# Two feed-forward stages of a macaron transformer are entered chunk by chunk

### What does this kernel compute?

```
x: (2, 1024, 256) float32, ln = layer norm over the last axis
x = x + 0.5 * ffn0(ln(x))        # gelu(x W1' + b1) W2' + b2, 256 -> 1024 -> 256
x = x + attn0(ln(x))             # 16 heads of 16, rotary, causal softmax, Wo
x = x + 0.5 * ffn0(ln(x))        # the same weights again
x = x + 0.5 * ffn1(ln(x))        # six blocks: gelu FFN + residual, layer norm between
x = x + attn1(ln(x))             # 16 heads of 128, 4 key/value heads, causal softmax, Wo, bias
x = x + 0.5 * ffn1(ln(x))        # the same six blocks again
```

### What was edited?

The first entry loads by need (one semaphore for each chunk of x, the weights in two halves) and norms, turns and splits chunk 0 alone before step 0; chunk 1 follows from before step 0 into it, chunks 2 and 3 are normed in step 0 and turned in steps 0 and 1. The second entry norms, turns and splits chunks 0 and 1 and splits the weights (H, Y, R in the list) in the last group of the first attention, chunks 2 and 3 in steps 0 and 1. The first block of phases 0 and 1 is unrolled. To keep the FFN's buffers clear, the attention's tiles are laid out anew, and query/key buffers become four instead of three, the first of them in `xb`; the weights of phase 1 are loaded when the fifth group's tiles are done. In the second attention the loop body of VectorE begins at another item of the same cyclic order, and the take and norm of the last chunk before it are put at other items.

```diff
-        QK = [(q_own[:, :, :], k_own[:, :, :])] \
-            + [tuple(xT[:, part, :, b * SEQ:(b + 1) * SEQ] for part in range(2)) for b in range(BATCH)]
+        xT_QK = [tuple(xT[:, part, :, b * SEQ:(b + 1) * SEQ] for part in range(2)) for b in range(BATCH)]
+        QK = [(q_xb[:, :, :], k_xb[:, :, :]), xT_QK[0], (q_own[:, :, :], k_own[:, :, :]), xT_QK[1]]
...
+        BEGUN = (1, 3)
...
-                if p.k == 3 and isinstance(blk, int) and blk == 0:
+                if p.pre and isinstance(blk, int) and blk == 0:
                     for c in range(1, CHUNKS):
                         step(at(blk, c, par, kind), at(blk, c - 1, par, kind))
                     return
...
         def first_block(p, at):
-            return p.k == 3 and isinstance(at[3], int) and at[3] == 0
+            return p.pre and isinstance(at[3], int) and at[3] == 0
...
                 if opening and c == 0 and j == LAG:
                     pe.wait_ge(w_split, 4 * (p.n0 + 1))
+                    if p.k == 1:
+                        pe.wait_ge(ring_free, len(RING))
...
+                if p.k == 0 and c == 0 and j == 1:
+                    pe_transpose_chunk(pe, 1)
...
-                if p.k == 0 and prev is None and 4 <= j < 8:
+                if p.k == 0 and c == 0 and j == 2:
+                    act_affine(act, 1, 1, 0)
+                if p.k == 0 and c == 2 and 4 <= j < 8:
                     act_split_a0(act, j - 4)
...
+                    if p.k == 0:
+                        for half in (2, 3):
+                            dve.wait_ge(x_loaded[half], 16)
+                        dve.wait_ge(xn_ready, 2)
...
+                if p.k == 0 and c == 0 and j == 3:
+                    dve_low_input(dve, 1, 1)
...
         def dve_entry(dve, p):
-            if not p.pre or p.k == 3:
+            if p.k != 0:
                 return
-            s = p.s0 - CHUNKS
-            parts = dve_norm(dve, s, 0, False, 0, p.norms0 - 1, CHUNKS)
-            for part in parts[:-CHUNKS]:
+            dve.wait_ge(x_loaded[0], 16)
+            for part in dve_norm(dve, 0, 0, False, 0, 0):
                 part()
-            for c in range(CHUNKS + 1):
-                if c < CHUNKS:
-                    parts[c - CHUNKS]()
-                if c > 0:
-                    dve_low_input(dve, s + c - 1, c - 1)
+            dve.wait_ge(x_loaded[1], 16)
+            dve.wait_ge(xn_ready, 1)
+            second = dve_norm(dve, 1, 1, False, 0, 1)
+            for part in second[:-1]:
+                part()
+            dve_low_input(dve, 0, 0)
+            second[-1]()
...
-            dve=("q1 low6- inv4- inv5- max0 low7- wo0- low8- max1 low9- wo1- low10- inv6- "
-               "max2 max3 low11- w0 max4 c1- inv7- w1 max5 wo2- low0 max6 wo3- low1 k0' "
-               "k1' max7 v0' low2 low3 inv0 v1' inv1 inv2 q0' inv3 c0 low4 low5"),
+            dve=("k0 k1 max7- v0 low2- low3- inv0- v1 inv1- inv2- q0 inv3- c0- low4- low5- "
+               "q1 low6- inv4- inv5- max0 low7- wo0- low8- max1 low9- wo1- low10- inv6- "
+               "max2 max3 low11- w0 max4 c1- inv7- w1 max5 wo2- low0 max6 wo3- low1"),
...
-            return {("v", 0, 0): [lambda: dve_take(e, p, at)], ("v", 0, 1): norm[:1], ("q", 0, 1): norm[1:2],
-                    ("max", 0, 0): norm[2:3], ("max", 0, 1): norm[3:4], ("max", 0, 2): norm[4:5],
-                    ("max", 0, 3): norm[5:], ("max", 0, 7): [lambda: dve_low_input(e, s, c)]}
+            return {("max", 0, 1): [lambda: dve_take(e, p, at)], ("max", 0, 2): norm[:2], ("max", 0, 3): norm[2:4],
+                    ("max", 0, 4): norm[4:5], ("max", 0, 5): norm[5:], ("max", 0, 7): [lambda: dve_low_input(e, s, c)]}
...
+                if g == GROUPS - 3:
+                    sp.wait_ge(t_ready, T_GROUP * 5)
                     load(1, 0, xb_raw)
...
+            begin = {0: [("Y", 0)], 1: [("Y", 1)], 2: [("Y", 2), ("H", 0)], 3: [("Y", 3), ("H", 1)],
+                     4: [("Y", 4), ("H", 2)], 5: [("Y", 5), ("H", 3)], 6: [("R", 0, 0), ("R", 0, 1)],
+                     8: [("Y", 6)], 10: [("R", 1, 0), ("R", 1, 1)]}
...
             for i in range(steps + AV_LAG):
+                todo += begin.get(i - (GROUPS - 1) * len(TILE_STEPS), [])
...
+            def turn_early(c, k):
+                dst = ring(("R", c, k))
+                pe.wait_ge(xn_early, c + 1)
+                for t in range(TPC):
+                    last = nc.tensor.transpose(dst[:, t * PART:(t + 1) * PART], xn[:, t, k * PART:(k + 1) * PART],
+                                               ident[:])
+                last.then_inc(ring_ready, 1)
...
+            def high_early(c, k):
+                n, src = ring_bank(("R", c, k))
+                act.wait_ge(ring_ready, n + 1)
+                nc.scalar.activation(xT[:, 0, k, c * CHUNK:(c + 1) * CHUNK], src, ACT.Copy).then_inc(ring_high, 1)
...
+            early = dve_early_norm(dve, phase(1))
+
+            def begin_next(part):
+                if part == 0:
+                    dve.wait_ge(ring_free, RING.index(("O", 0, 3)) + 1)
+                early[part]()
+
+            def low_early(c, k):
+                _, src = ring_bank(("R", c, k))
+                dve.wait_ge(ring_high, BY_BOTH.index(("R", c, k)) + 1)
+                cols = slice(c * CHUNK, (c + 1) * CHUNK)
+                nc.vector.tensor_tensor(xT[:, 1, k, cols], src, xT[:, 0, k, cols].bitcast(f32), ALU.subtract)\
+                    .then_inc(ring_free, 1)
...
-            for t in range(CHUNKS):
-                tiles = slice(t * TPC, (t + 1) * TPC)
...
+            load_x(0)
+            sp.dma_start(ident[:], a["ident"]).then_inc(tab_loaded, 16)
+            load_first(0, w_first)
+            load_x(1)
+            sp.dma_start(b1[:], a["b1"]).then_inc(tab_loaded, 16)
+            load_first(1, w_loaded)
+            load_x(2)
+            load_x(3)
...
-                if p.pre and k != 3:
-                    x_ready(act, k)
-                    entry_high(act, p)
-                pre_posts(act, k, lambda p, s, c: act_affine(act, s, c, 0))
+                if k == 0:
+                    entry_high(act, p, (0, 1))
+                    act_affine(act, 0, 0, 0)
+                    entry_high(act, p, (2, 3))
...
-                pre_posts(pe, k, lambda p, s, c: pe_transpose_chunk(pe, s))
+                if k == 0:
+                    pe_transpose_chunk(pe, 0)
```

More of the change, by code:

```diff
@@ L72, in build @@
         xT = sb("xT", [PART, 2, KD, TOKENS], f32r)
-        xb = sb("xb", [PART, TILES, DIM])
+        xb_in = ExitStack()
+        xb = sb("xb", [PART, TILES, DIM], f32, xb_in)
+        xb_in.close()
+        q_xb = sb("q_xb", [PART, 2, SEQ], f32r)
+        k_xb = sb("k_xb", [PART, 2, SEQ], f32r)
         rb = sb("rb", [PART, TPC, DIM])
@@ L99, in build @@
         wraw = sb("wraw", [PART, 2, KD * HIDDEN], f32, ffn)
-        w = [sb(f"w{p}", [PART, 2, 2, KD * HIDDEN], f32r, ffn) for p in range(2)]
+        w = [sb(f"w{p}", [PART, 2, 2, KD * HIDDEN], f32r, ffn) for p in (1, 0)][::-1]
         gel = sb("gel", [PART, 4, CHUNK], f32, ffn)
@@ L139, in build @@
         turn.close()
-        pT0_first = sb("pT0_first", [PART, P_STEPS - 1, GROUP, CHUNK], f32, att)
-        sb("past_rope", [PART, 2, CHUNK], f32, att)
-        k_own = sb("k_own", [PART, 2, SEQ], f32r, att)
+        ctxT0 = sb("ctxT0", [PART, 2, KD, SEQ], f32r, att)
+        ctx_raw = sb("ctx_raw", [PART, 2, CHUNK], f32, att)
+        ctx_n = sb("ctx_n", [PART, QT, DIM], f32, att)
+        nmx = sb("nmx", [PART, 2, PART], f32, att)
+        nmT = sb("nmT", [GROUP * QT, 2, 2, PART], f32r, att)
+        rec = sb("rec", [PART, TPC, GROUP], f32, att)
+        sb("past_w", [PART, 4 * KD * HIDDEN - 2 * KD * SEQ - 2 * CHUNK - QT * DIM - 6 * PART - TPC * GROUP], f32, att)
+        v_second = sb("v_second", [PART, QT, HEADS * VW + HD0], f32, att)
+        pT0_last = sb("pT0_last", [PART, GROUP, CHUNK], f32, att)
+        sb("past_hid", [PART, 12 * CHUNK - QT * (HEADS * VW + HD0) - GROUP * CHUNK], f32, att)
+        w_o = sb("w_o", [PART, 2, KD * DIM], f32r, att)
         att.close()
+        V_F = (v_first, v_second)
         PT0 = [pT0_first[:, n, :, :] for n in range(P_STEPS - 1)] + [pT0_last[:, :, :]]
-        QK = [(q_own[:, :, :], k_own[:, :, :])] \
-            + [tuple(xT[:, part, :, b * SEQ:(b + 1) * SEQ] for part in range(2)) for b in range(BATCH)]
+        xT_QK = [tuple(xT[:, part, :, b * SEQ:(b + 1) * SEQ] for part in range(2)) for b in range(BATCH)]
+        QK = [(q_xb[:, :, :], k_xb[:, :, :]), xT_QK[0], (q_own[:, :, :], k_own[:, :, :]), xT_QK[1]]
         qk_dram = nc.dram_tensor("qk_dram", (2, DIM, 2, TOKENS), f32, kind="Internal").ap()
@@ L151, in build @@
         y_ps = ps[:, YPS:YPS + 2, :].rearrange("p b (t e) -> p (b t) e", e=DIM)
-        in_loaded = sem("in_loaded")
+        x_loaded = [sem(f"x_loaded_{c}") for c in range(CHUNKS)]
+        tab_loaded = sem("tab_loaded")
+        rows_loaded = sem("rows_loaded")
+        w_first = sem("w_first")
```

(130 more changed lines are left out.)

67 lines of the change are left out of this document (28 added, 39 removed).

### What did one profiled run look like?

The page is one execution under the profiler, slowest core; times in us unless marked ns, Lnnn a source line. Parts: engine busy times, 40 slices in busy tenths (PEclk is TensorE's granted clock), DMA queues, the critical chain, the costliest instruction groups (busy, mean ns, idle before and its releaser), DMA issues. The chain is left out here.

```text
span 2685.4 us, 49914 instructions
## 1 busy us (share of the span) xinstructions
PE 2532.3 (94%) x16744; PEld 2112.5 (79%) x16744; DVE 1836.7 (68%) x3996; ACT 1395.0 (52%) x2456; POOL 396.2 (15%) x302
## 2 busy tenths in 40 slices
PE   3987999869999999998999999999999999999999
PEld 3874445358888888887888888888888788888888
DVE  4666777457667766776777777777777677777773
ACT  3522555645555555554655555655555555555553
POOL 2022000011122221232010010010000222212220
PEclk9997888979999999999999999999999999999999
DMA  4045323000000000000000000000000000000000
GB/s 160 0 102 126 42 40 42 2 32 32 1 32 31 0 31 31 0 21 20 1 21 1 20 20 0 20 20 0 20 31 1 32 32 1 32 31 0 31 1 32
DMA packets 18955, 73.48 MB, mean 27 GB/s; under 512 B 3328, under 2 KB 8192, under 8 KB 15616
## 3 DMA queue, kind: packets, MB, share of 16 engines
q1 hardware_dynamic: 18816, 71.78, 9.6%
HBM read 61.02 MB, written 10.49 MB: 27 GB/s over the span
## 5 line engine op out<-in xcount | busy, mean ns | idle before, releaser
L357 PEld LDWEIGHTS ps<-w,hid 128*128 128x128 f32 x5376 | 699.2, 190 | 56.2 <-DVE rb L433 14.6
L357 PE MATMUL ps<-w,hid 128*128 128x256 f32 x5376 | 719.7, 283 | 2.0 <-DVE rb L433 1.5
L326 PE MATMUL ps<-xT,w 128*128 (+1 forms) x2688 | 705.2, 398 | 0.0
L510 DVE TENSOR_TENSOR hid<-gel,hid 128x512 fp32r<-128x512 f32 x448 | 403.5, 911 | 350.4 <-ACT hid L398 342.0
L392 ACT ACTIVATE gel<-ps,b 128x512 f32<-128x512 f32 x448 | 307.0, 686 | 556.7 <-issue 545.9
L326 PEld LDWEIGHTS ps<-xT,w 128*128 128x128 f32 x2688 | 479.6, 190 | 78.7
L398 ACT ACTIVATE hid<-gel 128x512 fp32r<-128x512 f32 x448 | 272.9, 622 | 0.0
L872 PE MATMUL ps<-pT,v_sb 128*128 128x512 f32 (+3 forms) x1152 | 261.2, 357 | 1.9 <-DVE pT L996 1.9
L846 PE MATMUL ps<-k_sb,q_sb 128*128 128x512 f32 (+3 forms) x1152 | 252.9, 353 | 5.4 <-DVE q_sb L1014 5.4
L1489 DVE TENSOR_REDUCE nmx<-ps 128x1 f32<-128x512 f32 (+3 forms) x384 | 196.1, 552 | 73.8 <-PE ps L1293 51.7
L985 DVE TENSOR_REDUCE negmax<-ps 128x1 f32<-128x128 f32 (+7 forms) x256 | 192.3, 752 | 77.4 <-PE ps L849 76.0
(11 more groups left out here) (123 smaller groups left out, 2959.0 us busy)
## 6 DMA issues: line engine op xcount, KB each, us to landing
wraw<-in_wffn SPq DMA_DIRECT2D x12, 2048.0 KB, 7.7
wraw<-in_w_a SPq DMA_DIRECT2D x8, 1280.0 KB, 5.4
qk_dram<-rope_hl SPq DMA_DIRECT2D x16, 512.0 KB, 3.1
xT<-qk_dram SPq DMA_DIRECT2D x60, 128.0 KB, 6.5
xb<-in_wffn SPq DMA_DIRECT2D x2, 2048.0 KB, 14.4
q_own<-qk_dram SPq DMA_DIRECT2D x18, 128.0 KB, 5.7
k_own<-qk_dram SPq DMA_DIRECT2D x18, 128.0 KB, 7.5
x<-in_x SPq DMA_DIRECT2D x4, 512.0 KB, 5.5
```

What stands on the lines that cost most here:

```text
L326: last = nc.tensor.matmul(ps[:, HPS + j % 4, :], w[par][:, wp, 0, k * HIDDEN + j * PART:k * HIDDEN + (j + 1) * PART], xT[:, xp, k, bass.ds ...
L357: last = nc.tensor.matmul(y_ps[:, t, :], hid[:, hp, j % 4, t * PART:(t + 1) * PART], w[par][:, wp, 1, j * DIM:(j + 1) * DIM], start=j == 0 ...
L510: nc.vector.tensor_tensor(hid[:, 1, j % 4, :], gel[:, j % 4, :], hid[:, 0, j % 4, :].bitcast(f32), ALU.subtract).then_inc(low_done, 1)
```

### How fast was the old version?

| | |
|---|---|
| time, median of 3 runs | 2677.61 us (2675.47 to 2684.28) |
| the profiled execution | 2687.19 us, span 2685.4 us |
| TensorE busy | 2532.3 us (94%), mean granted clock 0.972 |
| VectorE, ScalarE, GpSimd busy | 68%, 52%, 15% |
| load of x (4 of 512 KB), issue to landing | 5.5 us median |
| load of FFN weights for phases 0 and 1 (2048 KB) | 14.4 us median |
| high parts of phase 0's weights, ScalarE, 4 quarters | 3.90 us |
| high part of a 128x512 tile, ScalarE | about 0.6 us |

### What was expected?

The prediction took TensorE to carry the span, standing idle at two entries where the change acts. It summed 2677.6 - 26 (first entry) - 20 (second entry) = 2632 us, likely between 2616 and 2648.

### Faster or slower?

Change in run time: -1.5%.

The changed kernel takes 2635.8 us (median of 4 runs, 2631.14 to 2645.56), the kernel before 2676.54 us in the same comparison (2673.21 to 2684.28): ratio 0.9848, 95% interval 0.9827 to 0.9870, so 40.7 us less. The profiled execution has a span of 2629.2 us (2685.4 before); the two profiled executions thus lie 56.2 us apart, more than the medians. TensorE is busy 2508.8 us (95%), at a mean granted clock of 0.984 (0.972 before). In the page's slices TensorE now shows 6 tenths in the first (3 before), and no slice around the second entry is under 7.

The account below looks back on a forecast made before the run.

Parts of the forecast that it names:

- First entry: 30 us earlier, net 26: First FFN entry: first large matmul near 19 us, not 49.50; after three turnings and a little waiting, net 26 us.
- Second entry: 28 us removed, 6 us paid, 2 us of turning: Attention's end to FFN: nearly all 28 us idle removed, 6 paid in last group, 2.2 of turning; net 20 us.
- The price: Last group of first attention: ScalarE's added copies and high parts, VectorE's small operations meeting the GpSimd split; 6 us.
- The strongest way to the other side: Last-group turnings wait for VectorE; second attention's steps wait anew every group: 46 us eaten, 2690 us; chance of slower 0.02.
- The first attention about zero, give or take 4: Fourth query/key buffer and moved loop bodies touch stretches where TensorE hardly waits: about zero, give or take 4 us.

### Why was the prediction right?

The forecast was 2632 us, between 2616 and 2648; 2635.8 us was measured. The gain is the idle time of TensorE at the two entries of the FFN stages: with both entries put back, and all else as changed, the kernel takes 2672.6 us, against 2635.8 with them and 2676.5 without any of the change. So 36.8 of the 40.7 us are the entries, or 35.9 where each time is taken by its ratio to the kernel before of its own comparison (2676.54 and 2679.35 us). The mechanism held; the size did not quite: the forecast had 46 us for the two entries, and some luck is in how near the sum came, since the rest of the change, put at zero, brought 4.8 us (0.8 to 8.8) and made up for part of the missing ten.

- **First entry: 30 us earlier, net 26.** The mechanism was right, the size a little off. The forecast was that the first large matmul needs only the first chunk and half the weights, and begins near 19 us. It came at 22.64 us, 26.9 us earlier than 49.50; the first projection behind the stage came 21.9 us earlier. Putting this entry back alone costs 23.9 us (2659.7 us; 20.3 by the ratios). The forecast had seen that the second chunk's norm stands ahead of chunk 0's low part, and that small VectorE operations take some 2.2 us beside the GpSimd split (the low parts of the FFN's weights), but it did not count how many would: three of them, 2.27, 2.19 and 2.26 us instead of 0.16 each, held up the low part until 21.27 us although its inputs were there at 15.36. Inside the stage 5.0 us were given back (95.47 to 100.45 us from the first matmul to the projection), where the forecast had 4: three turnings of about 1.0 us and a wait of 1.67 us for a norm.

- **Second entry: 28 us removed, 6 us paid, 2 us of turning.** The forecast was that weights, norm and turning move into the last group of heads, at a price there. From the end of the weighted sums to the FFN's first matmul the stretch fell from 43.5 to 15.0 us, the 28 us forecast. The price was mis-sized: the last group grew from 26.1 to 35.3 us, 9.2 instead of 6 (to the start of its last weighted sum, 35.7 and 9.6). From the FFN's first matmul to the end 3.1 us more went, where 2.2 was forecast. Sum by the traces 16.2 us, not 20. Putting this entry back alone costs 22.9 us (2658.7 us; 19.0 by the ratios); without the first seven of the attention's eight groups of heads, whose time goes with the clock (below), the profiled spans differ by 14.7 us.

- **What the price of the last group is.** The forecast named ScalarE's added copies first and VectorE beside the GpSimd split second. It was the second: with the norm put whole ahead of the split the group takes 28.3 us instead of 35.7, at the same ScalarE work. In the changed kernel VectorE takes up the norm's chain just when the split begins, after 6.67 us idle behind a product of TensorE that stands earlier in its order; four small operations then take 2.11 to 2.30 us instead of 0.17, and the turning of chunk 0 on TensorE waits 4.03 us for them in the order of its instructions. Of the 9.6 us by which the group grew, 4.0 are this wait. Some 3.4 go with TensorE's granted clock, which lay at its lower level from about 480.2 to 493.8 us (0.81 over the group, 1.00 with the norm ahead; TensorE busy 26.7 against 23.5 us): four tile matmuls took 1.22 us in it, and 0.73 at full clock. The clock fell a microsecond before the wait, so the wait did not set it off, and what did is open; whether the wait kept it low for longer is not shown either. The last 2.2 us (28.3 against 26.1) are left for ScalarE's copies and the turnings. The strongest way to the other side, as the forecast put it, began with just this wait; it was real, but once and a few microseconds long. Its second half, new waits in every group of the second attention, did not come: from its first projection to its last weighted sum it took 854.2 us, and 853.1 before.

  The Trainium skill, page "SBUF — State Buffer", section "SBUF: two separate sides", says that VectorE and GpSimd share one pair of ports under an exclusive lock held for a whole instruction, wanted by a VectorE operation with two SBUF inputs or in a two-port mode. By that rule the small operations wait for one GpSimd instruction each; the trace agrees, 2.1 to 2.3 us against about 2.3 us for one of the four GpSimd quarters (9.34 us in all), and the statistics, which read one input, kept their 1.41 us.

- **The first attention about zero, give or take 4.** In the two profiled executions it was 16.6 us faster in the first seven groups, which would have been a second cause of the gain. It is not shown to be one of the change: the same seven groups with the same four buffers took 241.7, 254.7, 256.0, 264.4 and 246.0 us in five kernels, at granted clocks of 0.93, 0.86, 0.85, 0.82 and 0.91, and 258.3 us at 0.85 in the kernel before. Two of the five, with the second entry put back, issue the same instructions there, and took 264.4 and 246.0 us. With both entries put back the rest of the change is worth 4.8 us by the ratio (0.8 to 8.8). Which of its parts (layout, buffers, loads, loop bodies) brings that was not tried, and it may be none of them: in the profiles, without the seven groups, the two spans differ by 4.9 us, 2.1 from the first projection to the first score tile (103.8 against 101.7, at clocks of 0.91 and 0.97) and 3.3 from the last group to the FFN (43.5 against 40.2, at 0.62 and 0.68), and behind that by nothing (2108.7 and 2109.0).

- **Do the two entries add up?** Putting back one entry alone costs 23.9 and 22.9 us, both together 36.8, not 46.8. Most of this gap is no interaction of the two: by the ratios it is 20.3 and 19.0 against 35.9 us, and in the profiled executions, without the seven groups, the spans are 2387.5 us with both, 2409.1 and 2402.2 with the first or the second put back, and 2422.2 with neither, so 21.6 and 14.7, together 36.3, against 34.7 us.

- **What stays open.** Why the clock differs from execution to execution, and what the rest of the change is worth at the same clock.

### What carries over to other kernels?

When a stage needs all its inputs before the first matmul, look at what the first matmul alone needs, and move the rest under the work behind it; price the move by the engine that must do the added work, and also by the engine that it blocks. Put a chain of small VectorE operations before or after a GpSimd stream, not beside it: here each of up to four operations took 2.1 to 2.3 us instead of 0.17, and a TensorE instruction waited for the chain, in order, for 4.0 us. And see which idle time an engine has ahead of the stream: the same chain fitted there whole. Before a stretch's difference between two profiles is put down to a change, compare its granted clock, and the same stretch in other runs of the same instructions.

### What did the runs show of the hardware that was not expected?

TensorE's granted clock in a stretch of some 250 us differed from execution to execution at the same instructions: 0.82 to 0.93 over the first seven groups, 264.4 to 241.7 us, though TensorE was busy for more than nine tenths of the stretch in each. Of its two levels (1.2 and 2.4 GHz) it was at the lower one for a different share each time; what sends it there was not found. In these profiles the 22.7 us between the two ends are about as much as one of the two entries brings, and single runs of the kernel before went the same way: 2671.31 us at a mean clock of 0.981, 2685.8 us at 0.972. In the last group, too, the clock fell before the wait that looked like its cause, and with the norm ahead of the split it did not fall, though TensorE did the same work up to that point.
